# Graph layer on one core: POOL issues gathers for two groups in one run, two PSUM banks each for first layer and sums

## The chip, the cores and the metric

The kernel runs on one core of a Trainium2 chip. The metric is the device time of one launch in microseconds (us), the median of several runs. Instructions stand on the core's engines: PE (TensorE), DVE (VectorE), ACT (ScalarE), POOL (GpSimd) and SP (SyncE, which only issues transfers). Each engine takes its own instructions in order; engines wait for one another by semaphores.

## The reference

A graph layer on 3125 nodes with 160 features (64 scalars, 32 vectors of 3) and 53,125 edges sorted by target. Cut to what is computed:

```
h  = relu(layernorm(x))                                   # (3125, 160)
xs = h[:, :64] @ W1_s / 8 ; xv = vectors of h @ W1_v      # the "table", one row of 160 per node
w  = silu(edge_embed @ fc_w1 + fc_b1) @ fc_w2 + fc_b2     # (53125, 192) weights of each edge
m  = w * table[src], combined with the 4 numbers sh of each edge   # (53125, 96 + 96*3)
agg = segment_sum(m, dst)                                 # sum over the edges of each target node
out = agg @ W2 + h @ Wsc ; gate with silu ; x + h + gated
```

## The kernel before, in words

**Tiles.** 128 edges are a tile, four tiles a group of 512 edges; there are 104 groups, and the loops go by turns of four groups (26 turns, i; the group's place in its turn is the slot u, 0 to 3; group number q = 4 i + u). 125 nodes are a node tile; 25 of them.

**First stage** (up to about 44 us): layer norm of the nodes, the table written to DRAM, indices prepared. It is not touched, except for the number of small index loads.

**Second stage** ("passes", L513 on): for each group
- SP loads the embeddings of the edges (L517 to L521);
- POOL issues one indirect DMA per tile, which gathers 128 rows of the table into `gath` (L561 to L575). `gath` has four slots of four tiles. Before group q it waits until the products of group q - 4 are made (`p_prod`, the slot is free) and until the weights of group q - 2 are done (`p_w`);
- PE multiplies the first layer (`hidden`, L879, into `hid_ps`, half of bank 0), ACT applies silu to it (L606) and copies the biases into the PSUM banks of the weights ("seed", L636), PE adds the second layer to them (`weights`, L895; banks 2 to 5, two per parity of the group);
- DVE multiplies weights by gathered rows (`products`, L710) and forms the selectors `S` (L703); PE multiplies products by selectors, 20 matmuls of a group (`scatter`, L913), into `out_ps`, bank 6; DVE adds the four windows of 12 nodes to the running sums `agg` (`add_windows`, L746). Since `out_ps` is one bank, a scatter waits until the sums of the group before are added (`p_agg`, L919).

Group q passes through PE in a skewed order (`step`, L952): first layer of q, weights of q - 1, scatter of q - 2.

**Tiles that POOL doesn't gather.** From turn 1 on, the last tile of slot 3 is computed from gathered raw rows of x: DVE normalises them (`raw_rows`, L800), PE transposes and multiplies (L888 to L892), ACT copies into `gath` (L629). In the last turns one more tile of slot 1 (NS = 5 turns) and one of slot 2 (NA = 2 turns) are fetched row by row, one DMA of 640 bytes per edge, on the queues of SP (28 rows per turn, L528) and ACT (12 per turn, L662); ACT copies them into `gath` (L612, L617).

**Node tiles.** From turn 3 on each turn finishes a node tile: ACT copies its sums (L588), PE multiplies by the output weights (`node_tile`, L945, six matmuls into `o_ps`, bank 7), ACT applies silu (L598), DVE gates and adds the input (L772, L766, L778), SP stores. `last` (L838) handles the last group tile by tile.

The order on each engine is written out by hand; nothing is reordered by a scheduler. PE loops over turns 4 to 24 and has the rest unrolled; the other engines unroll more.

Of the kernel before, what the change touches and what calls it, by code (L numbers as in the profile page):

```python
# [46 lines left out]
NS, ROWS = 5, 28  # L47
SLOW_FROM = NI - NS
NA, ACT_ROWS = 2, 12
# [8 lines left out]
def build(nc, x, src_raw, src_t, src_q, dst_t, dst_q, sh_t, emb_t, w1s, w1v, fc1, fb1, fc2, fb2, w2s, w2v, wscs, wscv, out):  # L58
    ctx = ExitStack()
    with ctx:  # L60
# [345 lines left out]
        def node_pe(pe):  # L406
# [4 lines left out]
            for t in range(NN + 2):  # L411
# [7 lines left out]
                if t >= 2:  # L419
# [4 lines left out]
                    if u >= 6:  # L424
# [29 lines left out]
        p_emb = [sem(f"p_emb{u}") for u in range(SLOTS)]  # L454
# [8 lines left out]
        n_cols, n_ps, n_act, n_xh, n_gate, n_res, n_out = (  # L463
            sem("n_" + n) for n in ("cols", "ps", "act", "xh", "gate", "res", "out"))
        pass_sems = p_emb + p_gath + p_last + p_slow + [p_rstat, p_rmv, p_rstd, p_rinv, p_rsub, p_rh, p_prime, p_seed, p_M, p_hidps, p_hid, p_w, p_prod, p_S, p_out, p_agg, p_win,
                                      n_cols, n_ps, n_act, n_xh, n_gate, n_res, n_out]

        hid_ps = ps[:, 0, 0:2 * TE]
# [21 lines left out]
        def out_ps(q):  # L490
            bank = 0 if isinstance(q, int) and q == NQ - 2 else 6
            return ps[:, bank, 0:QT * WIN * AC].rearrange("p (j n c) -> p j n c", j=QT, c=AC)


        def last_ps(j):
            lo = WIN * AC * (j % 2) * (j < 2)
            return ps[:, (2, 2, 3, 6)[j], lo:lo + WIN * AC].rearrange("p (n c) -> p n c", c=AC)


        o_ps = [ps[0:NTN, 7, 0:WN], ps[0:NTN, 7, 0:WN], ps[0:NTN, 1, 0:WN]]  # L500
# [12 lines left out]
        def passes():  # L513
            with nc.Block() as block:
                @block.sync
                def _(sp):
                    def step(i, u):  # L517
                        q = i * SLOTS + u
                        if not (isinstance(i, int) and i == 0):
                            sp.wait_ge(p_hidps, q - SLOTS + 1)  # L520
                        sp.dma_start(emb[0:2 * NB, u, :], emb_t[:, bass.ds(q * 2 * TE, 2 * TE)]).then_inc(p_emb[u], 16)  # L521
# [13 lines left out]
                    for i in range(NI):  # L535
                        n0 = ROWS * (i - 1)
                        n1 = min(n0 + ROWS, NS * TE)
                        for u in range(SLOTS):
                            step(i, u)
# [42 lines left out]
                def _(act):  # L582
# [18 lines left out]
                    def step(i, u, tile=None):  # L601
# [4 lines left out]
                        ins = nc.scalar.activation(hid[:, u % 2, :, :].rearrange("p g e -> p (g e)"), hid_ps, ACT.Silu,  # L606
# [17 lines left out]
                        if with_raw and u == 1:  # L624
                            ins = nc.scalar.copy(hrT[:, :, :], rawT_ps)
# [60 lines left out]
                def _(dve):  # L686
# [59 lines left out]
                    def add_windows(q, u, cols, more=True):  # L746

                        dve.wait_ge(p_out, q + 1)
                        for j in range(QT):
                            if more and j == 0:  # L750
                                matches(q + 2)
                            if more and j == 1:
                                selectors(q + 2, u)
                            if not (isinstance(q, int) and q == 0 and j == 0):
                                dve.wait_ge(p_agg, q * QT + j)
                            a = agg[:, bass.ds(cols[j], WIN * AC)]
                            nc.vector.tensor_tensor(a, out_ps(q)[:, j, :, :].rearrange("p n c -> p (n c)"), a,  # L757
# [8 lines left out]
                    def with_input(t):  # L766
                        if not (isinstance(t, int) and (t == 0 or of(t))):
                            dve.wait_ge(n_res, t)
                        nc.vector.scalar_tensor_tensor(xh[of(t)][:, :], z_flat[:, bass.ds(t * D, D)], 0.0,
                                                       x_flat[:, bass.ds(t * D, D)], ALU.max, ALU.add).then_inc(n_xh, 1)  # L770
# [7 lines left out]
                    def residual(t):  # L778
                        dve.wait_ge(n_xh, t + 1)
# [31 lines left out]
                    def step(i, u, tile=None):  # L811
# [4 lines left out]
                        else:  # L816
# [3 lines left out]
                            add_windows(q - 2, u, cols)  # L820
                        if isinstance(i, int) and q == NQ - 1:
                            return last(tile)
                        products(i, q, u)
                        if tile is not None:
                            if u == 1:
                                with_input(tile)
                            if u == 2:
                                gated(tile)
                        if u == 2 and not (isinstance(i, int) and (i < RAW_FROM - 1 or i + 1 >= RAW_TO)):

                            if not (isinstance(i, int) and i < RAW_FROM):
                                dve.wait_ge(p_hidps, q)
# [200 lines left out]
```

## Time and profile before

| | |
|---|---|
| median of 3 runs | 537.33 us (537.1 to 538.13) |
| profiled execution | 535.79 us, its span 534.1 us |
| mean granted clock of TensorE | 0.947 |
| busy: PE, DVE, ACT, POOL | 466.7, 358.2, 204.3, 389.5 us |
| gathers of the table on POOL | 384, busy 364.6 us |
| DMA | 44.07 MB, mean 83 GB/s |

The span runs from the first instruction to the last; the 1.7 us between it and the execution's time lie around it. Busy time counts an engine's own instructions; waits, and the issuing of transfers from SP and ACT, are not in it. The idle time noted at an instruction is that of its engine just before it, with what ended it. A granted clock of 1.00 is the full 2.4 GHz, 0.50 is 1.2 GHz.

### The profile page before, as it was taken

The page shows a single profiled execution, that of the slowest core. Times are in us where ns is not written, and L with a number is a line of the kernel's source. Part 1 is how long each engine was busy: PE and PEld are TensorE (multiplying, and loading weights), DVE is VectorE, ACT ScalarE, POOL GpSimd, SP SyncE. Part 2 cuts the span into 40 slices and gives each one's busy share as a digit, 9 for nine tenths or more (in the row PEclk, how much of TensorE's full clock was granted, in tenths as well). Part 3 has the DMA queues.
Part 4 walks back from the last instruction along what each step waited for, and adds up shares of the span by engine and source line. Part 5 has one row for each costly group of instructions (what it writes and reads, how often), then busy time and mean ns, then how long its engine had stood idle before and what let it go on. Part 6 is the DMA issues. An engine that isn't in the chain of part 4 may idle for free.

```text
span 534.1 us, 18179 instructions
## 1 busy us (share of the span) xinstructions
PE 466.7 (87%) x5423; PEld 349.3 (65%) x5423; DVE 358.2 (67%) x1235; ACT 204.3 (38%) x420; POOL 389.5 (73%) x421
## 2 busy tenths in 40 slices
PE   7945698889899889988998998998989989999996
PEld 6923566667567656765765676676667657776775
DVE  7976776665676566676666766756766765677675
ACT  4834433343343333433343343433433443444441
POOL 7777377777777777777777777777777777777770
PEclk9986899899899889999998998998998999999997
DMA  9942122222222222322222222222223223222221
GB/s 217 276 125 72 36 76 71 72 72 77 78 75 72 78 77 69 79 72 74 79 73 78 73 75 77 73 75 78 78 69 78 77 68 82 74 77 72 75 72 31
DMA packets 36407, 44.07 MB, mean 83 GB/s; under 512 B 10609, under 2 KB 29597, under 8 KB 36357
## 3 DMA queue, kind: packets, MB, share of 16 engines
q0 software_dynamic: 19584, 33.45, 23.4%
q1 hardware_dynamic: 15851, 9.89, 7.1%
q10 hardware_dynamic: 922, 0.24, 0.2%
q14 instruction: 39, 0.32, 0.2%
q8 instruction: 11, 0.18, 0.1%
HBM read 39.54 MB, written 4.00 MB: 82 GB/s over the span
## 4 chain that ended last, share of the span: by engine, by line
PE 48%; DVE 17%; POOL 14%; issue 11%; DMA 7%; DVEq 2%; ACT 0%; SPq 0%; ACTq 0%; POOLq 0%
PE ps L899 15%; POOL gath L573 14%; PE ps L909 9%; PE ps L886 7%; DMA gath<-table,src_sb 6%; PE ps L904 6%; DVE P L719 4%; DVE agg L757 3%; PE ps L941 2%; PE ps L905 2%; PE ps L934 1%; DVE agg L396 1%; DVE P L714 1%; PE ps L892 1%; DVE stats L297 1%
## 5 line engine op out<-in xcount | busy, mean ns | idle before, releaser
L573 POOL DMA_INDIRECT gath<-table,src_sb x384 | 364.6, 949 | 124.0 <-issue 104.8
L909 PE MATMUL ps<-S,P 128*64 128x24 f32 x2496 | 167.9, 219 | 0.0
L899 PE MATMUL ps<-fc_sb,hid 128*128 128x384 f32 x416 | 161.3, 513 | 0.0
L909 PEld LDWEIGHTS ps<-S,P 128*64 128x64 f32 x2496 | 156.7, 140 | 0.0
L904 PE MATMUL ps<-S,P 128*64 128x36 f32 x832 | 117.0, 235 | 44.5 <-DVE agg L757 44.4
L904 PEld LDWEIGHTS ps<-S,P 128*64 128x64 f32 x832 | 80.7, 136 | 104.9 <-DVE agg L757 67.6
L714 DVE TENSOR_TENSOR P<-ps,gath 128x512 f32<-128x512 f32 x103 | 71.2, 691 | 115.8 <-PE ps L899 63.3
L606 ACT ACTIVATE hid<-ps,fb_sb 128x256 f32<-128x256 f32 x104 | 49.2, 473 | 184.3 <-PE ps L886 109.7
L905 PE MATMUL ps<-S,P 128*64 128x12 f32 x832 | 107.5, 207 | 0.0
L757 DVE TENSOR_TENSOR agg<-ps,agg 128x48 f32 x412 | 84.6, 205 | 29.8 <-DVE agg L757 5.0
L719 DVE TENSOR_TENSOR P<-ps,gath 128x384 f32<-128x384 f32 x206 | 104.3, 548 | 0.0
L899 PEld LDWEIGHTS ps<-fc_sb,hid 128*128 128x128 f32 x416 | 80.8, 204 | 34.2 <-issue 6.1
L886 PE MATMUL ps<-emb,fc_sb 128*128 128x256 f32 x208 | 77.5, 457 | 11.8 <-ACT hid L606 11.8
L636 ACT COPY ps<-fb_sb 128x768 f32<-128x768 f32 x104 | 83.9, 806 | 8.0 <-DVE P L719 8.0
L905 PEld LDWEIGHTS ps<-S,P 128*64 128x64 f32 x832 | 82.6, 139 | 0.0
L886 PEld LDWEIGHTS ps<-emb,fc_sb 128*128 128x128 f32 x208 | 33.5, 202 | 16.4 <-issue 13.1
L588 ACT COPY aggT<-agg 128x500 f32<-128x500 f32 x24 | 27.0, 1124 | 34.4 <-DVE agg L757 34.4
L705 DVE TENSOR_TENSOR S<-M,sh_sb 128x192 f32<-128x192 f32 x104 | 37.3, 359 | 0.7
L598 ACT ACTIVATE gates<-ps 125x32 f32<-125x32 f32 x25 | 4.9, 197 | 77.0 <-PE ps L941 68.8
L699 DVE TENSOR_TENSOR M<-iota,dstrel 128x48 f32<-128x48 f32 x104 | 21.4, 206 | 11.2 <-issue 7.1
L228 POOL DMA_INDIRECT raw<-x,raw_i x24 | 23.2, 967 | 7.3 <-issue 7.0
L941 PE MATMUL ps<-wo_v,aggT 96*125 96x32 f32 x144 | 18.4, 264 | 0.0
(122 smaller groups left out, 352.2 us busy)
## 6 DMA issues: line engine op xcount, KB each, us to landing
slow<-table SPq DMA_DIRECT2D x645, 0.6 KB
gath<-table,src_sb POOLq DMA_INDIRECT x384, 2.5
slow<-table ACTq DMA_DIRECT2D x256, 0.6 KB
out<-res SPq DMA_DIRECT2D x24, 78.1 KB
x_sb<-x SPq DMA_DIRECT2D x5, 350.0 KB
emb<-emb_t SPq DMA_DIRECT2D x104, 16.0 KB
table<-prod SPq DMA_DIRECT2D x3, 420.0 KB
sh_sb<-sh_t SPq DMA_DIRECT2D x1, 840.0 KB
```

What stands on the lines that cost most here:

```text
L573: nc.gpsimd.indirect_dma_start(gath[:, u, j, :], None, table, bass.IndirectOffsetOnAxis(ap=src_sb[:, t:t + 1], axis=0)).then_inc(arrived, 16)
L606: ins = nc.scalar.activation(hid[:, u % 2, :, :].rearrange("p g e -> p (g e)"), hid_ps, ACT.Silu, bias=fb1_sb[:, 0:1])
L636: nc.scalar.copy(w_ps(u)[:, :, 0:WN], fb2_sb[:, :].unsqueeze(1).broadcast_to([128, QT, WN])).then_inc(p_seed, 1)
L705: nc.vector.tensor_tensor(S[:, u % 2, :, :, :], M[:, :, :].unsqueeze(3).broadcast_to([128, QT, WIN, 4]), sh_sb[:, bass.ds(q * QT, QT), :]. ...
L714: nc.vector.tensor_tensor(pu[:, :, 0:128].rearrange("p j (a m) -> p j a m", a=2), w[:, :, 0:128].rearrange("p j (a m) -> p j a m", a=2), g ...
L719: ins = nc.vector.tensor_tensor(pu[:, :, 128:PC].rearrange("p j (c a m) -> p j c a m", c=NC, a=2)[:, :, :, a, :], w[:, :, lo:lo + V0].unsq ...
L757: nc.vector.tensor_tensor(a, out_ps(q)[:, j, :, :].rearrange("p n c -> p (n c)"), a, ALU.add).then_inc(p_agg, 1)
L886: ins = nc.tensor.matmul(hid_ps, fc1_sb[:, :], emb[:, u, :], start=True, stop=True)
L899: ins = nc.tensor.matmul(w_ps(u)[:, 2 * g:2 * g + 2, 0:WN], hid[:, u % 2, g, :], fc2_sb[:, :, :], start=False, stop=True, skip_group_check ...
L904: nc.tensor.matmul(oj[0:64, :, 0:3], pj[:, 64:128], sj[:, :, 1:4], start=True, stop=True)
L905: nc.tensor.matmul(oj[0:64, :, 3], pj[:, 0:64], sj[:, :, 0], start=True, stop=True)
L909: ins = nc.tensor.matmul(oj[64:128, :, c:4:3 - c], pj[:, lo:lo + 64], sj[:, :, 0:2 + c:1 + c], start=(c == 0), stop=(c == NC - 1), skip_gr ...
```

## The change

1. **POOL.** Waits stand only before even groups, for two groups at once: the products of groups q - 4 and q - 3, and the weights of group q - 1 (before: q - 2). The gathers of two groups then go out in one run.
2. **First layer.** `hid_ps` alternates between banks 0 and 1, and PE computes the first layer one group earlier: that of q + 1, the weights of q - 1, the scatter of q - 2. The raw rows' pieces move with it, from slot 1 to slot 0, and on DVE from slot 2 to slot 0.
3. **Sums.** `out_ps` alternates between banks 6 and 7; a scatter waits for the sums of the group before last. The node tile's output stays in bank 7, beside the sums of slots 1 and 3: so DVE waits for the node tile's gates (`n_act`) before the first sum of slot 1, and PE for the gating (`n_gate`) before the scatter of slot 3. The gating moves from slot 2 to slot 1.
4. **Row fetches.** 6 and 3 tiles instead of 5 and 2, at 32 and 18 rows per turn instead of 28 and 12.
5. **Embeddings** are loaded for two groups in one DMA. At the end, the inputs of the last two node tiles are prepared a turn earlier (on a semaphore of their own), and `last` takes the sums of group 101 and the first products ahead of a residual.

On POOL at the start of the pass, before (groups 0 to 3, then groups 4 and 5):

```order
L573 DMA gath<-table,src_sb 128x160 [waits s_tabw]
L573 DMA gath<-table,src_sb 128x160 x15
L573 DMA gath<-table,src_sb 128x160 [waits p_w,p_prod]
L573 DMA gath<-table,src_sb 128x160 x3
L573 DMA gath<-table,src_sb 128x160 [waits p_w,p_prod]
L573 DMA gath<-table,src_sb 128x160 x3
```

and now (groups 0 to 3, then 4 and 5 in one run, then 6 and 7):

```order
L575 DMA gath<-table,src_sb 128x160 [waits s_tabw]
L575 DMA gath<-table,src_sb 128x160 x15
L575 DMA gath<-table,src_sb 128x160 [waits p_w,p_prod]
L575 DMA gath<-table,src_sb 128x160 x7
L575 DMA gath<-table,src_sb 128x160 [waits p_w,p_prod]
L575 DMA gath<-table,src_sb 128x160 x6
```

The wait ahead of group 5 is gone, and group 4's asks for more.

On PE at the start of the pass, before (the x_sb matmuls only fill banks; fc1 is the first layer, fc2 the weights, the first row on S the scatter of group 0):

```order
L876 MATMUL ps<-x_sb 128x448 x2
L886 MATMUL ps<-emb,fc1_sb 128x256
L876 MATMUL ps<-x_sb 128x448 x2
L886 MATMUL ps<-emb,fc1_sb 128x256
L899 MATMUL ps<-fc2_sb,hid 128x2x192 x2
L886 MATMUL ps<-emb,fc1_sb 128x256
L899 MATMUL ps<-fc2_sb,hid 128x2x192 x2
L904 MATMUL ps<-S,P 64x12x3
```

and now:

```order
L894 MATMUL ps<-emb,fc1_sb 128x256
L884 MATMUL ps<-x_sb 128x448 x2
L894 MATMUL ps<-emb,fc1_sb 128x256
L884 MATMUL ps<-x_sb 128x448 x2
L894 MATMUL ps<-emb,fc1_sb 128x256
L907 MATMUL ps<-fc2_sb,hid 128x2x192 x2
L894 MATMUL ps<-emb,fc1_sb 128x256
L907 MATMUL ps<-fc2_sb,hid 128x2x192 x2
L912 MATMUL ps<-S,P 64x12x3
```

Four first layers stand ahead of the first scatter instead of three.

On DVE at the start of the pass, before (products of group 0, moments of the raw rows, matches and selectors, products of group 1):

```order
L714 TENSOR_TENSOR P<-ps,gath 128x4x128 [waits p_w,p_gath0]
L719 TENSOR_TENSOR P<-ps,gath 128x4x3x32 x2
L787 BN_STATS raw_stats<-raw 128x6 [waits s_raw2]
L787 BN_STATS raw_stats<-raw 128x6 x5
L790 BN_AGGR raw_mv<-raw_stats 128x2 [waits p_rstat]
L790 BN_AGGR raw_mv<-raw_stats 128x2 x5
L699 TENSOR_TENSOR M<-iota,dstrel 128x48 [waits p_S]
L705 TENSOR_TENSOR S<-M,sh_sb 128x192 [waits p_M]
L714 TENSOR_TENSOR P<-ps,gath 128x4x128 [waits p_w,p_gath1]
```

and now:

```order
L716 TENSOR_TENSOR P<-ps,gath 128x4x128 [waits p_w,p_gath0]
L721 TENSOR_TENSOR P<-ps,gath 128x4x3x32 x2
L811 TENSOR_TENSOR hr<-raw,raw_mean 128x160
L815 SCALAR_TENSOR_TENSOR hr<-hr,raw_rstd 128x160 [waits p_rsub]
L795 BN_STATS raw_stats<-raw 128x6 [waits s_raw2]
L795 BN_STATS raw_stats<-raw 128x6 x5
L798 BN_AGGR raw_mv<-raw_stats 128x2 [waits p_rstat]
L798 BN_AGGR raw_mv<-raw_stats 128x2 x5
L701 TENSOR_TENSOR M<-iota,dstrel 128x48 [waits p_S]
L707 TENSOR_TENSOR S<-M,sh_sb 128x192 [waits p_M]
L716 TENSOR_TENSOR P<-ps,gath 128x4x128 [waits p_w,p_gath1]
```

The raw row's two instructions have moved ahead of group 1's products; before, they came after those of group 2.

The diff, cut to its core:

```diff
-NS, ROWS = 5, 28
+NS, ROWS = 6, 32
-NA, ACT_ROWS = 2, 12
+NA, ACT_ROWS = 3, 18
...
-        hid_ps = ps[:, 0, 0:2 * TE]
+        def hid_ps(u):
+            return ps[:, u % 2, 0:2 * TE]
...
-        def out_ps(q):
-            bank = 0 if isinstance(q, int) and q == NQ - 2 else 6
-            return ps[:, bank, 0:QT * WIN * AC].rearrange("p (j n c) -> p j n c", j=QT, c=AC)
+        def out_ps(u):
+            return ps[:, 6 + u % 2, 0:QT * WIN * AC].rearrange("p (j n c) -> p j n c", j=QT, c=AC)
...
-        o_ps = [ps[0:NTN, 7, 0:WN], ps[0:NTN, 7, 0:WN], ps[0:NTN, 1, 0:WN]]
+        o_ps = [ps[0:NTN, 7, 2 * TE:2 * TE + WN], ps[0:NTN, 1, 0:WN], ps[0:NTN, 0, 0:WN]]
...
-                    def step(i, u):
+                    def embeddings(i, u):
                         q = i * SLOTS + u
-                        if not (isinstance(i, int) and i == 0):
-                            sp.wait_ge(p_hidps, q - SLOTS + 1)
-                        sp.dma_start(emb[0:2 * NB, u, :], emb_t[:, bass.ds(q * 2 * TE, 2 * TE)]).then_inc(p_emb[u], 16)
+                        if i > 0:
+                            sp.wait_ge(p_hidps, q - SLOTS + 2)
+                        sp.dma_start(emb[0:2 * NB, u:u + 2, :], emb_t[:, q * 2 * TE:(q + 2) * 2 * TE].rearrange(
+                            "p (u e) -> p u e", u=2)).then_inc(p_emb[u // 2], 16)
...
-                        if q >= SLOTS:
-                            pool.wait_ge(p_prod, q - SLOTS + 1)
-                            pool.wait_ge(p_w, q - 1)
+                        if q >= SLOTS and q % 2 == 0:
+                            pool.wait_ge(p_prod, q - SLOTS + 2)
+                            pool.wait_ge(p_w, q)
...
+                            if tile is not None and j == 0:
+                                dve.wait_ge(n_act, tile + 1)
...
                         if tile is not None:
                             if u == 1:
+                                gated(tile)
                                 with_input(tile)
-                            if u == 2:
-                                gated(tile)
-                        if u == 2 and not (isinstance(i, int) and (i < RAW_FROM - 1 or i + 1 >= RAW_TO)):
+                        if u == 0 and not (isinstance(i, int) and (i < RAW_FROM - 1 or i + 1 >= RAW_TO)):
...
+                            if u == 3 and isinstance(i, int) and i == NI - 2:
+                                with_input(NN - 2)
+                                with_input(NN - 1)
-                    def last(tile):
-
+                    def last(tile, u, third):
+                        cols, rest = columns(NQ - 2), columns(NQ - 1)
+                        add_windows(NQ - 3, u, third)
+                        last_products(0)
                         residual(tile)
-                        last_products(0)
-                        with_input(NN - 2)
                         last_products(1)
-                        with_input(NN - 1)
...
-                        if not (isinstance(q, int) and q < 1):
-                            pe.wait_ge(p_hid, q)
-                        ins = nc.tensor.matmul(hid_ps, fc1_sb[:, :], emb[:, u, :], start=True, stop=True)
+                        pe.wait_ge(p_emb[u // 2], (i + 1) * 16)
+                        if not (isinstance(q, int) and q < 2):
+                            pe.wait_ge(p_hid, q - 1)
+                        ins = nc.tensor.matmul(hid_ps(u), fc1_sb[:, :], emb[:, u, :], start=True, stop=True)
...
-                        if isinstance(q, int) and q == NQ - 2:
-                            pe.wait_ge(p_hid, NQ)
-                        elif not (isinstance(q, int) and q < 1):
-                            pe.wait_ge(p_agg, q * QT)
+                        if not (isinstance(q, int) and q < 2):
+                            pe.wait_ge(p_agg, (q - 1) * QT)
...
-                        hidden(i, q, u)
+                        if u < SLOTS - 1:
+                            hidden(i, q + 1, u + 1)
+                        elif not (isinstance(i, int) and i == NI - 1):
+                            hidden(i + 1, q + 1, 0)
                         if not (first and u < 1):
                             weights(q - 1, u - 1)
                         if not (first and u < 2):
+                            if tile is not None and u == 3:
+                                pe.wait_ge(n_gate, tile + 1)
                             scatter(q - 2, u)
```

## Rows read from the trace of the kernel before

**Rows 1.** The page, part 1: busy us of each engine, share of the span, instructions.
```profile
PE 466.7 (87%) x5423; PEld 349.3 (65%) x5423; DVE 358.2 (67%) x1235; ACT 204.3 (38%) x420; POOL 389.5 (73%) x421
```

**Rows 2.** The page, part 5: the gathers; busy us, mean ns, idle before them.
```profile
L573 POOL DMA_INDIRECT gath<-table,src_sb x384 | 364.6, 949 | 124.0 <-issue 104.8
```

**Rows 3.** POOL in order of time: start us, duration us, operation, [idle before].
```profile
52.22 0.95 POOL L573 DMA_INDIRECT gath<-table,src_sb  x1 [0.30 <-issue]
56.22 0.94 POOL L573 DMA_INDIRECT gath<-table,src_sb  x1 [3.06 <-DVE P L719]
...
65.43 0.94 POOL L573 DMA_INDIRECT gath<-table,src_sb  x1 [4.52 <-PE ps L899]
...
520.66 0.95 POOL L573 DMA_INDIRECT gath<-table,src_sb  x1 [0.30 <-issue]
```

**Rows 4.** PE in order of time, start of the pass.
```profile
59.52 0.22 PE L904 MATMUL ps<-S,P 128*64 128x36 f32 x1 [4.07 <-DVE agg L757]
```

**Rows 5.** The chain that ended last: start us, us, what; before the second restart.
```profile
62.57 2.08 PE ps L899 x4
```

**Rows 6.** DVE in order of time, start of the pass.
```profile
51.72 1.45 DVE L787 BATCH_NORM_STATS2 raw_stats<-raw 128x6 f32<-128x160 f32 x6
...
54.11 0.69 DVE L714 TENSOR_TENSOR P<-ps,gath 128x512 f32<-128x512 f32 x1
...
55.64 1.45 DVE L787 BATCH_NORM_STATS2 raw_stats<-raw 128x6 f32<-128x160 f32 x6
...
60.81 0.32 DVE L803 TENSOR_TENSOR hr<-raw,raw_mean 128x160 f32<-128x160 f32 x1
61.16 0.33 DVE L807 SCALAR_TENSOR_TENSOR hr<-hr,raw_rstd 128x160 f32<-128x160 f32 x1
```

**Rows 7.** PE in order of time, one turn of the loop.
```profile
213.71 0.25 PE L904 MATMUL ps<-S,P 128*64 128x36 f32 x1 [0.98 <-DVE agg L757]
...
215.23 0.70 PE L886 MATMUL ps<-emb,fc_sb 128*128 128x256 f32 x2
...
215.98 1.46 PE L899 MATMUL ps<-fc_sb,hid 128*128 128x384 f32 x4
...
218.89 0.46 PE L934 MATMUL ps<-w_s,hTt 96*125 96x96 f32 x2
...
220.22 0.68 PE L886 MATMUL ps<-emb,fc_sb 128*128 128x256 f32 x2
...
221.49 1.48 PE L899 MATMUL ps<-fc_sb,hid 128*128 128x384 f32 x4
...
224.42 0.70 PE L886 MATMUL ps<-emb,fc_sb 128*128 128x256 f32 x2
...
227.92 0.70 PE L886 MATMUL ps<-emb,fc_sb 128*128 128x256 f32 x2
```

**Rows 8.** The chain that ended last: gathers on their way.
```profile
187.14 3.36 DMA gath<-table,src_sb
...
513.17 2.57 DMA gath<-table,src_sb
```

**Rows 9.** PE in order of time, the longest idle time of another turn.
```profile
250.85 0.25 PE L904 MATMUL ps<-S,P 128*64 128x36 f32 x1 [2.52 <-DVE agg L757]
```

**Rows 10.** Stretches: length us, busy us of each engine (instructions), granted clock, DMA.
```profile
252.00:254.00 2.00, 2.00 (x16) 1.61 (x14) 1.45 (x6) 0.25 (x1) 1.39 (x3) 0.50 0.26 70
...
496.65:515.40 18.75, 18.75 (x221) 13.91 (x220) 13.13 (x47) 8.62 (x20) 14.26 (x15) 1.00 0.27 73
```

**Rows 11.** ACT in order of time: three row fetches issued.
```profile
308.26 1.24 ACTq L662 DMA_DIRECT2D slow<-table  x3
```

**Rows 12.** DVE in order of time, the end.
```profile
520.97 0.28 DVE L776 TENSOR_TENSOR res<-ps,gates 125x96 f32<-125x96 f32 x1
...
524.09 1.23 DVE L757 TENSOR_TENSOR agg<-ps,agg 128x48 f32 x4
```

**Rows 13.** ACT in order of time, the end.
```profile
523.57 0.40 ACT L590 COPY hTt<-hT 96x250 f32<-96x250 f32 x1
```

More of the change, by code:

```diff
@@ L453, in build @@
         res = [sb(f"res{k}", [NTN, D]) for k in range(3)]
-        p_emb = [sem(f"p_emb{u}") for u in range(SLOTS)]
+        p_emb = [sem(f"p_emb{h}") for h in range(SLOTS // 2)]
         p_gath = [sem(f"p_gath{u}") for u in range(SLOTS)]
@@ L462, in build @@
         p_prime, p_seed, p_M = (sem("p_" + n) for n in ("prime", "seed", "M"))
[L463 to L464 removed]
+        n_cols, n_ps, n_act, n_xh, n_xlast, n_gate, n_res, n_out = (
+            sem("n_" + n) for n in ("cols", "ps", "act", "xh", "xlast", "gate", "res", "out"))
         pass_sems = p_emb + p_gath + p_last + p_slow + [p_rstat, p_rmv, p_rstd, p_rinv, p_rsub, p_rh, p_prime, p_seed, p_M, p_hidps, p_hid, p_w, p_prod, p_S, p_out, p_agg, p_win,
[L466 to L468 removed]
+                                      n_cols, n_ps, n_act, n_xh, n_xlast, n_gate, n_res, n_out]
+        def hid_ps(u):
+            return ps[:, u % 2, 0:2 * TE]
         rawT_ps = ps[0:VD, 0, 2 * TE:4 * TE].rearrange("p (a n) -> p a n", a=2)
@@ L538, in _ @@
                         for u in range(SLOTS):
-                            step(i, u)
+                            if u % 2 == 0:
+                                embeddings(i, u)
                             if i == 1 and u == 0:
@@ L605, in step @@
                             act.wait_ge(p_w, q - 1)
-                        ins = nc.scalar.activation(hid[:, u % 2, :, :].rearrange("p g e -> p (g e)"), hid_ps, ACT.Silu,
+                        ins = nc.scalar.activation(hid[:, u % 2, :, :].rearrange("p g e -> p (g e)"), hid_ps(u), ACT.Silu,
                                                    bias=fb1_sb[:, 0:1])
@@ L623, in step @@
                         with_raw = RAW_FROM <= i < RAW_TO
-                        if with_raw and u == 1:
+                        if with_raw and u == 0:
                             ins = nc.scalar.copy(hrT[:, :, :], rawT_ps)
@@ L744, in columns, with add_windows @@
                             max_val=(N - 1) * AC, skip_runtime_bounds_check_because="base is clamped to [0, N)")[1]
-                    def add_windows(q, u, cols, more=True):
+                    def add_windows(q, u, cols, more=True, tile=None):
                         dve.wait_ge(p_out, q + 1)
@@ L769, in with_input @@
                         nc.vector.scalar_tensor_tensor(xh[of(t)][:, :], z_flat[:, bass.ds(t * D, D)], 0.0,
-                                                       x_flat[:, bass.ds(t * D, D)], ALU.max, ALU.add).then_inc(n_xh, 1)
+                                                       x_flat[:, bass.ds(t * D, D)], ALU.max, ALU.add).then_inc(
+                                                           n_xlast if of(t) else n_xh, 1)
                     def gated(t):
@@ L778, in residual @@
                     def residual(t):
-                        dve.wait_ge(n_xh, t + 1)
+                        if of(t):
+                            dve.wait_ge(n_xlast, of(t))
+                        else:
+                            dve.wait_ge(n_xh, t + 1)
                         dve.wait_ge(n_gate, t + 1)
@@ L819, in step @@
                                 dve.wait_ge(n_cols, tile + 1)
-                            add_windows(q - 2, u, cols)
-                        if isinstance(i, int) and q == NQ - 1:
-                            return last(tile)
+                            if isinstance(i, int) and q == NQ - 1:
+                                return last(tile, u, cols)
+                            add_windows(q - 2, u, cols, tile=tile if u == 1 else None)
                         products(i, q, u)
@@ L948, in node_tile @@
                             pe.wait_ge(n_gate, t)
-                        own_part(o_ps[0], hTt[:, 0, :], hTt[:, 1, :])
-                        sums_part(o_ps[0], [aggT[:, k, :] for k in range(AC)])
+                        own_part(o_ps[of(t)], hTt[:, 0, :], hTt[:, 1, :])
+                        sums_part(o_ps[of(t)], [aggT[:, k, :] for k in range(AC)])
                     def step(i, u, tile=None):
@@ L961, in step @@
                             node_tile(tile)
+                    hidden(0, 0, 0)
                     for i in range(LEAD + 1):
@@ L968, in _ @@
                             step(i, u, i - LEAD if i >= LEAD else None)
-                    with pe.Fori(LEAD + 1, RAW_TO) as i:
+                    with pe.Fori(LEAD + 1, RAW_TO - 1) as i:
                         for u in range(SLOTS):
                             step(i, u, i - LEAD)
-                    for u in range(SLOTS):
-                        step(RAW_TO, u, RAW_TO - LEAD)
+                    for i in range(RAW_TO - 1, NI):
+                        for u in range(SLOTS):
+                            step(i, u, i - LEAD)
                     weights(NQ - 1, SLOTS - 1)
```

14 lines of the change are left out of this document (6 added, 8 removed).

## Prediction

> **What bounds the kernel now.** The shares of busy time come first, and they mislead: PE 87%, POOL 73% [rows 1]. The costliest groups come next: the 384 gathers on POOL are 949 ns each, and of the 124.0 us that POOL sat idle before them 104.8 us are "issue", time in which it waited for nothing [rows 2]. So I read POOL in order of time. From 65.43 us to 520.66 us 364 gathers start, one every (520.66 - 65.43) / 363 = 1.254 us [rows 3]; that is the 0.95 us of a gather and the 0.30 us between two, so there is no room for a wait. The reader is to see that POOL is full for 456 of 534 us. Two real waits stand ahead of that, 3.06 and 4.52 us [rows 3]. PE in order of time is the cross-check: one turn of four groups takes it 3.66 (215.23 to 218.89) + 1.33 + 4.20 + 3.50, and 3.50 again for the fourth group, 16.2 us [rows 7], while a turn of 15 gathers takes POOL 18.8 us. PE's busy time is stretched by waits and by the clock. So the time is: when POOL starts its unbroken run, plus the gathers left times 1.254, plus what follows the last one.
>
> **Where POOL's unbroken run starts.** Before, group 4's four gathers are issued from 56.22 us on, and group 5 waits until 65.43 for the weights of group 3 (p_w, 4) [rows 3]. The gathers from group 5 on are 364; counted with group 4's four, the run might as well have begun at 65.43 - 5.02 = 60.4. After, groups 4 and 5 form one run and wait for that same weights(3), so the first wait becomes longer and the question is when weights(3) ends. Before, it ended at 62.57 + 2.08 = 64.65 [rows 5], because scatter(1) had stood 4.07 us for the sums of group 0 to leave the one bank [rows 4], and PE came back slower (2.08 against 1.48 us [rows 5, 7]). After, scatter(1) has a bank of its own and waits for products(1) alone. Those end at 55.64 before [rows 6]; the two instructions for the raw row (60.81 to 61.49, 0.68 us [rows 6]) now stand ahead of them on DVE, so 56.3. PE's pieces, from start to start: scatter 1.52 (213.71 to 215.23), first layer with the raw rows' product 1.27, weights 4.20 - 1.27 - 1.52 = 1.41 (1.48 to their own end), plain first layer 3.50 - 1.52 - 1.41 = 0.57, with transposes 0.75 [rows 7]. So 56.4 + 1.52 + 0.57 + 1.48 = 60.0. From the end of the weights to POOL's gather took 65.43 - 64.65 = 0.78 [rows 3, 5]. POOL restarts at 60.8. Bounds: 60.1 if the raw row finds room, 64.3 if PE runs all three pieces at half speed. I take 60.8, since PE now idles only 0.8 us there, nearest to the 0.98 us of [rows 7], after which no step was longer.
>
> **How many gathers are left.** Two more tiles come by row fetches, so 382 gathers in all and 382 - 16 = 366 after the restart. The last one starts at 60.8 + 365 x 1.254 = 518.5 instead of 520.66: -2.1 us. By parts: the two tiles give -2.5, the start +0.4.
>
> **Do the new waits open gaps?** A run now waits for the weights of the group just in front, and behind that wait stand 6 to 8 gathers. I count from the run's start, t = 0; the gather before it landed 2.57 us after its own start [rows 8], so at 1.3; products take 1.53 (54.11 to 55.64 [rows 6]).
> Run of slots 0 and 1 (8 gathers, 10.0 us): weights(slot 1) must be done when it ends. Slot 2's products of the turn before are ready at -0.9; PE follows with scatter, first layer with the raw product, weights and reaches 3.4; slot 3's products are ready at 2.9, so PE goes straight on: scatter 1.52, node tile 1.33, first layer 0.57, weights 1.48 [rows 7], 8.3. Margin 1.7; 0.45 from turn 20 on, where the run is 7 gathers, 8.75 us.
> Run of slots 2 and 3 (8.75 us): slot 1's products are ready at 2.9; the gating instruction (0.28 [rows 12]), on which the scatter into bank 7 now waits, makes it 3.3; scatter, first layer, weights: 6.9. Margin 1.9; 0.6 from turn 23 on (7.5 us).
> So no gap as long as each piece takes what it took. A late landing, 3.36 us in place of 2.57 [rows 8], uses 0.8 of that: only the late runs could lose 0.2 to 0.4 each. I put 0.5 us in the sum; the bounds are 0 and the 10 us of the first rival.
>
> **What else moves.** DVE now waits for the gates of the node tile before the sums that precede products(slot 1); behind that wait stand these sums and products. The node tile ends at 6.3, ACT's two gates shortly after, and DVE is at slot 0's products until 7.9: nothing. Row fetches: 6 more per turn on ACT at 1.24 / 3 = 0.41 us [rows 11], 2.5 us, and 4 more on SP; ACT is busy 38% [rows 1]. The tightest place is slot 1, where five fetches instead of three follow the gates, so the seed for weights(slot 2) may come 0.8 us later; PE would then be ready for slot 1's scatter at 12.8 instead of 12.0, and that waits for its products until 13.3 anyway. From turn 22 on ACT has none. SP's last rows are issued in turn 24 and used in turn 25. Paired loads of the embeddings are asked for at least three groups ahead: nothing.
>
> The Trainium skill (Perfetto Trace Analysis, DMA Optimizations) warns that DMAs under 2 KB carry a significant overhead each, and these row fetches are 640 bytes. By that rule 256 more of them would be a loss; the row on ACT prices them at 0.41 us on queues that have room, and the sum keeps its -2.5 for the two tiles.
>
> **The end.** From the last run's start to the end of the kernel stands the same chain: sums of group 101, the copy of its columns on ACT (to 523.97), then the sums of 102 at 524.09 [rows 12, 13], the last products and sums. The gating at 520.97 no longer stands ahead of it, 0.2 to 0.3 us; the inputs and the residual leave this stretch too, but DVE waits there anyway. I take -0.3; bounds 0 and -1.
>
> **Sum.** -2.1 + 0.5 - 0.3 = -1.9 us against the profiled execution, 535.79 us, whose span is 534.1: 533.9. The median of the runs is 537.33, 1.5 us above it; the forecast is made on the median: 535.4 us. Its own range is -3.6 to -1.1: 533.7 to 536.2.
>
> **Rivals.**
> 1. Slower: the short leash. Place: the wait for weights(slot 1) at the start of the run of slots 2 and 3. PE's idle time changes shape: before, one wait of about 1.0 or 2.5 us per turn [rows 7, 9]; after, by the reckoning above, 1.3 us before slot 1's scatter (12.0 to 13.3) and 1.1 before slot 2's. After the 2.52 us wait at 250.85 the granted clock stood at 0.50, that is 1.2 GHz, in 252 to 254 us [rows 9, 10]; after the 0.98 us it did not fall [rows 7]. If two waits of 1.1 to 1.3 us bring it down each turn for some 3 us, the chain of 8.3 becomes 9.8, and with 0.78 for POOL to start 10.5: 0.5 us in each of 17 turns and 0.3 in six, 10 us, 545. If in every second turn, 540. It decides from 3.5 us of gaps on. For it: nothing gives PE less to wait for while POOL is the bound. Against: each wait is shorter than the one that cost the clock. Chance 0.14.
> The Trainium skill (TensorE: Matmul & The Clock Gate, A second HAM failure mode: psum-queue depth-cycling) tells of a kernel whose short idle times between groups, as it cycled through PSUM banks, made the clock swing between its two levels. By that rule this rival would be the likeliest case; no row of this trace shows it for a wait as short as 1.0 us.
> 2. Also slower: weights(3) is not earlier (PE slow there, or work in front of it that I don't see), POOL restarts at 65.4, and 366 gathers from there end 2.5 us later, less 0.3: 539.5. Chance 0.08.
> 3. No change: the end is set by PE. In 496.65 to 515.40 PE is busy for all 18.75 us at granted clock 1.00 [rows 10], and the last turns have 13 gathers, 16.3 us, against PE's 16.2. If PE can't follow, what is saved there is waited for again: the end's -0.3 and some tenths are left, -0.6: 536.7. For it: that full stretch. Against: the wait for the sums of the group before, which is part of it, goes. Chance 0.22.
>
> **How the numbers follow.** Forecast 0.56, rivals 0.14, 0.08 and 0.22. About 0.2%, 1.1 us, can be told from no change. Faster: 0.56; same: rival 3, 0.22; slower: rivals 1 and 2, 0.22. The range reaches below for 0.4 us of a better end and above into the milder cases of rivals 1 and 2: 533.3 to 539.0.
>
> **What would show it.** Right: POOL's first wait ends near 60.8 and is the only one over 0.5 us; 366 gathers at 1.25 us follow; the last starts near 519; PE has no wait of 4 us at 59, and two of 1.1 to 1.3 us per turn. Wrong: waits on PE's weights in front of every second run, granted clock near 0.5 in part of each turn, or a restart after 62.5.

## The result and the profile after

The changed kernel takes 597.5 us (median of 10 runs, 581.53 to 614.2), the kernel before in the same job 537.76 us (536.9 to 539.79). The ratio is 1.0858, 95% interval 1.0814 to 1.0903; it compares the three quickest of the changed kernel's runs, and the scatter of the others is part of what follows. Forecast were 535.4 us, 533.3 to 539.0: wrong in sign and far outside the range.

The page of after: busy times, the row of the gathers, and TensorE's granted clock in 40 slices (tenths).

```profile
PE 527.1 (88%) x5423; PEld 386.4 (65%) x5423; DVE 357.3 (60%) x1235; ACT 206.5 (35%) x422; POOL 386.8 (65%) x419
L575 POOL DMA_INDIRECT gath<-table,src_sb x382 | 361.8, 947 | 187.3 <-issue 110.1
PEclk9967988778997889777799877779978958679995
```

Against [rows 1, 2]: the gathers cost POOL the same, but it sits idle 187.3 us before them instead of 124.0, and PE is "busy" 60 us longer for the same matmuls, because its clock is down. The waits of after say on whom POOL waits (us in total, times, longest):

```profile
POOL gath L575 <- issue: 110.1, 360, 0.5
POOL gath L575 <- PE ps L907: 76.6, 21, 8.7
```

L907 is the second layer, the weights. The first of these 21 waits is the restart that the prediction worked out (start us, us, operation, [idle before]):

```profile
60.62 0.94 POOL L575 DMA_INDIRECT gath<-table,src_sb  x1 [7.46 <-PE ps L907]
```

From there to the last gather's start at 581.09 stand 366 gathers, one every (581.09 - 60.62) / 365 = 1.426 us in place of 1.254 [rows 3]. The gathers are no longer on the mean (947 ns, before 949); 365 x (1.426 - 1.254) = 62.8 us are waits. Against the kernel before, the last gather starts 581.09 - 520.66 = 60.4 us later, and what follows it takes 596.9 - 581.09 = 15.8 us in place of 534.1 - 520.66 = 13.4: together the 62.8 us by which the span grew.

**One turn.** POOL in order of time, from the run of turn 11's slots 2 and 3 to that of turn 12's; between them the eight gathers of slots 0 and 1 (290.40 to 299.15):

```profile
281.66 0.94 POOL L575 DMA_INDIRECT gath<-table,src_sb  x1 [2.49 <-PE ps L907]
...
289.16 0.94 POOL L575 DMA_INDIRECT gath<-table,src_sb  x1 [0.30 <-issue]
...
299.15 1.08 POOL L575 DMA_INDIRECT gath<-table,src_sb  x1 [0.30 <-issue]
302.70 0.94 POOL L575 DMA_INDIRECT gath<-table,src_sb  x1 [2.47 <-PE ps L907]
```

PE in the same turn: the scatter of slot 2, then first layers (L894) and weights (L907), of which the last row is weights(slot 1), for which POOL waits (scatters and node tile between them left out):

```profile
289.77 0.24 PE L912 MATMUL ps<-S,P 128*64 128x36 f32 x1 [1.79 <-DVE P L721]
...
291.88 1.22 PE L894 MATMUL ps<-emb,fc_sb 128*128 128x256 f32 x2
294.18 2.82 PE L907 MATMUL ps<-fc_sb,hid 128*128 128x384 f32 x4
...
299.95 0.68 PE L894 MATMUL ps<-emb,fc_sb 128*128 128x256 f32 x2
300.47 1.45 PE L907 MATMUL ps<-fc_sb,hid 128*128 128x384 f32 x4
```

Stretches of it (length, busy us of PE, PEld, DVE, ACT, POOL, granted clock, DMA):

```profile
289.16:290.66 1.50, 0.89 (x26) 0.90 (x27) 1.35 (x7) 0.80 (x1) 1.20 (x2) 0.95 0.21 56
290.66:292.16 1.50, 1.50 (x19) 1.45 (x17) 0.72 (x3) 1.09 (x2) 1.20 (x2) 0.50 0.31 82
...
295.16:296.66 1.50, 1.50 (x3) 0.39 (x2) 0.00 (x0) 0.00 (x0) 0.95 (x2) 0.50 0.30 83
296.66:298.16 1.50, 1.50 (x35) 1.23 (x35) 1.05 (x2) 0.73 (x2) 1.20 (x2) 0.77 0.23 57
298.16:299.66 1.50, 1.50 (x24) 1.47 (x20) 1.13 (x4) 0.45 (x1) 1.20 (x2) 1.00 0.29 80
```

Read as a ring: POOL stood 2.49 us before its run at 281.66 where 0.30 is usual, so it began 2.2 us late and slot 2's gathers landed late; PE idled 1.79 us before that slot's scatter; right behind it the granted clock stood at 0.50 (1.2 GHz) for some 6 us; weights took 2.82 us in place of 1.46; weights(slot 1) ended at 301.92 instead of the 298.7 that the reckoning at full clock gives (8.3 us behind the run's start at 290.40); POOL, whose run had ended, started 0.78 us later, at 302.70, late again by 2.2.

Most turns hand their delay on in this way, but not all: in turns 6, 9, 13 and 18 PE had idled 1.72 to 1.77 us behind a late run as well, and the clock stayed at 1.00. Turn 9 beside turn 12, from slot 2's scatter to the end of weights(slot 1), and the scatter and POOL in turn 9:

```profile
225.69:234.73 9.04, 9.04 (x110) 6.90 (x112) 5.84 (x20) 3.57 (x7) 6.91 (x8) 1.00 0.29 80
289.77:301.92 12.15, 12.15 (x110) 8.75 (x111) 7.40 (x26) 3.57 (x7) 8.03 (x9) 0.72 0.27 73
```

```profile
225.69 0.24 PE L912 MATMUL ps<-S,P 128*64 128x36 f32 x1 [1.75 <-DVE P L721]
```

```profile
226.36 0.95 POOL L575 DMA_INDIRECT gath<-table,src_sb  x1 [0.30 <-issue]
...
236.37 0.95 POOL L575 DMA_INDIRECT gath<-table,src_sb  x1 [0.30 <-issue]
```

The same 110 matmuls take 9.04 us at full clock and 12.15 in turn 12. At full clock weights(slot 1) ended 234.73 - 226.36 = 8.4 us behind the run's start, as reckoned, and POOL didn't wait. So it is mainly the clock that passes the delay on. Nor does it take a late run to begin: behind that on-time turn the clock fell after a wait of 1.11 us at 244.47, and POOL stood 5.89 us in turn 10.

The ring closes for the first time in turn 3, from an ordinary wait. PE's scatter, PE's stretch and POOL's next run there:

```profile
97.61 0.25 PE L912 MATMUL ps<-S,P 128*64 128x36 f32 x1 [1.50 <-DVE P L721]
```

```profile
97.50:99.00 1.50, 1.39 (x40) 1.39 (x40) 1.10 (x7) 0.91 (x2) 1.20 (x2) 1.00 0.38 111
99.00:113.00 14.00, 14.00 (x74) 9.61 (x74) 6.12 (x20) 4.12 (x9) 6.93 (x8) 0.51 0.20 52
```

```profile
113.76 0.94 POOL L575 DMA_INDIRECT gath<-table,src_sb  x1 [5.70 <-PE ps L907]
```

### The profile page after: what moved, and what is told of

Its sections match the earlier page's. It is cut to its first block, busy times and chain, and to the rows that moved or that the text cites. A ratio compares the mean times of both kernels' runs of the same rounds, so it can differ in the third digit from the quotient of the medians.

```text
span 596.9 us, 18827 instructions
## 1 busy us (share of the span) xinstructions
PE 527.1 (88%) x5423; PEld 386.4 (65%) x5423; DVE 357.3 (60%) x1235; ACT 206.5 (35%) x422; POOL 386.8 (65%) x419
## 4 chain that ended last, share of the span: by engine, by line
PE 50%; POOL 16%; issue 12%; DVE 10%; DMA 8%; DVEq 1%; ACT 1%; ACTq 1%; SPq 0%; POOLq 0%
PE ps L907 16%; POOL gath L575 16%; PE ps L917 9%; PE ps L894 7%; DMA gath<-table,src_sb 7%; PE ps L912 5%; DVE P L721 3%; PE ps L947 3%; PE ps L913 2%; PE ps L900 2%; PE ps L899 2%; PE ps L940 2%; DVE agg L396 1%; PE ps L945 1%; DVE stats L297 1%
## 5 line engine op out<-in xcount | busy, mean ns | idle before, releaser
L575 POOL DMA_INDIRECT gath<-table,src_sb x382 | 361.8, 947 | 187.3 <-issue 110.1
L907 PE MATMUL ps<-fc_sb,hid 128*128 128x384 f32 x416 | 184.9, 575 | 0.3
L917 PE MATMUL ps<-S,P 128*64 128x24 f32 x2496 | 181.4, 226 | 0.0
L917 PEld LDWEIGHTS ps<-S,P 128*64 128x64 f32 x2496 | 170.2, 150 | 0.0
L912 PE MATMUL ps<-S,P 128*64 128x36 f32 x832 | 124.9, 245 | 46.8 <-DVE P L721 43.5
L912 PEld LDWEIGHTS ps<-S,P 128*64 128x64 f32 x832 | 86.7, 146 | 117.6 <-issue 77.5
L907 PEld LDWEIGHTS ps<-fc_sb,hid 128*128 128x128 f32 x416 | 88.4, 224 | 41.4 <-issue 16.9
L761 DVE TENSOR_TENSOR agg<-ps,agg 128x48 f32 x412 | 84.3, 205 | 49.5 <-ACT res L601 21.1
L913 PE MATMUL ps<-S,P 128*64 128x12 f32 x832 | 113.1, 214 | 0.0
L894 PE MATMUL ps<-emb,fc_sb 128*128 128x256 f32 x208 | 84.6, 494 | 14.3 <-ACT hid L608 10.6
L913 PEld LDWEIGHTS ps<-S,P 128*64 128x64 f32 x832 | 89.6, 150 | 0.0
L894 PEld LDWEIGHTS ps<-emb,fc_sb 128*128 128x128 f32 x208 | 36.1, 216 | 20.2 <-issue 9.9
L947 PE MATMUL ps<-wo_v,aggT 96*125 96x32 f32 x144 | 21.9, 293 | 0.0
```

The lines of the kernel that those rows point to most:

```text
L575: nc.gpsimd.indirect_dma_start(gath[:, u, j, :], None, table, bass.IndirectOffsetOnAxis(ap=src_sb[:, t:t + 1], axis=0)).then_inc(arrived, 16)
L761: nc.vector.tensor_tensor(a, out_ps(u)[:, j, :, :].rearrange("p n c -> p (n c)"), a, ALU.add).then_inc(p_agg, 1)
L894: ins = nc.tensor.matmul(hid_ps(u), fc1_sb[:, :], emb[:, u, :], start=True, stop=True)
L907: ins = nc.tensor.matmul(w_ps(u)[:, 2 * g:2 * g + 2, 0:WN], hid[:, u % 2, g, :], fc2_sb[:, :, :], start=False, stop=True, skip_group_check ...
L912: nc.tensor.matmul(oj[0:64, :, 0:3], pj[:, 64:128], sj[:, :, 1:4], start=True, stop=True)
L913: nc.tensor.matmul(oj[0:64, :, 3], pj[:, 0:64], sj[:, :, 0], start=True, stop=True)
```

## The experiments

"Stalls" is POOL's idle time before gathers beyond 0.30 us each, in the profiled run; that of e4 is the longest of its four, 619.51 us. Ratios are to the kernel before on the same chip; where no interval stands they are those of the medians. The "leash" is how far POOL may run ahead of PE: which group's weights it waits for.

| | median us | ratio (95%) | clock | stalls us |
|---|---|---|---|---|
| before (in the five jobs) | 537.67 to 538.58 | 1 | 0.947 | 7.0 |
| changed kernel | 597.5 | 1.0858 (1.0814 to 1.0903) | 0.846 | 71.0 |
| e1 own waits | 534.2 | 0.9927 (0.9893 to 0.9962) | 0.938 | 4.9 |
| e2 short waits on before | 653.38 | 653.38 / 538.58 = 1.213 | 0.857 | 121.3 |
| e3 busy PE | 556.47 | 1.026 (1.0176 to 1.0344) | 0.945 | 31.0 |
| e4 rows back | 599.46 | 599.46 / 538.58 = 1.113 | 0.811 | 92.1 |
| e5 pairs, longer leash | 533.97 | 0.9925 (0.9895 to 0.9955) | 0.940 | 5.3 |
| e6 no wait on weights | 527.46 | 0.9815 (0.9795 to 0.9836) | 0.924 | 0 |
| e7 rows on before | 537.76 | 0.9995 (0.9968 to 1.0022) | 0.934 | 10.8 |
| e8 before, no wait on weights | 530.13 | 0.9883 (0.9844 to 0.9922) | 0.947 | 0 |
| e9 e6 again | 529.69 | 0.9832 (0.9815 to 0.985) | 0.929 | 0 |
| e10 e6, rows back | 533.62 | 0.9911 (0.9878 to 0.9945) | 0.931 | 0 |
| e11 pairs, no wait on weights | 533.4 | 0.9917 (0.9889 to 0.9944) | 0.919 | 3.1 |
| e12 before, two edits | 528.36 | 0.9838 (0.9812 to 0.9864) | 0.947 | 0.9 |

**e1.** The changed kernel with POOL's waits of before:

```diff
-                        if q >= SLOTS and q % 2 == 0:
-                            pool.wait_ge(p_prod, q - SLOTS + 2)
-                            pool.wait_ge(p_w, q)
+                        if q >= SLOTS:
+                            pool.wait_ge(p_prod, q - SLOTS + 1)
+                            pool.wait_ge(p_w, q - 1)
```

> The changed kernel with POOL's waits put back as they were before: ahead of every group, for the products of group q - 4 and the weights of group q - 2. All else stays (two banks each, bank 7 shared, 6+3 tiles by rows, reordered steps). Theory A (short leash and clock): POOL's wait for the weights of the group in front ties POOL to PE; PE's wait for late products costs the granted clock, the slow stretch delays those weights, POOL stalls, the products are late again. With the old waits the loop is open: POOL runs without a gap over 0.5 us from group 5 on, mean granted clock 0.94 or more, 528 to 536 us (382 gathers x 1.254 us; group 4 starts near 56, group 5 no longer waits for more than a few tenths). Theory B (the shared bank 7: DVE waits 21 us for the gates, PE for the gating) and theory C (six more row fetches per turn on ACT delay seed and first layer): still above 570 us, since both are left in.

Faster than before by 0.7%. With these waits back the loss is gone, though the shared bank 7, the new orders and the extra row fetches are all still in.

**e2.** The reverse edit on the kernel before, nothing else changed.

> The kernel before with POOL's waits of the change alone: two groups in one run, ahead of it the products of groups q - 4 and q - 3 and the weights of group q - 1. Theory A: this alone makes it slow, 570 us or more, stalls of 2 us or more ahead of the runs of slots 2 and 3 in most turns, mean granted clock 0.90 or less. Theories B and C: none of their parts are in it, so 537 to 541 us (only the start, where groups 4 and 5 go out together).

The waits alone do the harm, without second banks or new orders, and more of it than in the changed kernel (653 against 597.5 us): with these waits, the other parts of the change help. POOL in the middle of it; from turn 8 on every turn has such a row at slot 2, of 3.1 to 6.7 us, and turns 1 to 8 have one at slot 0:

```profile
300.83 0.95 POOL L573 DMA_INDIRECT gath<-table,src_sb  x1 [5.39 <-PE ps L899]
```

**e3.** The changed kernel, PE given matmuls to do that nothing uses, in its step of slot 0, before the scatter there, which is that of slot 2's group (the one that idled 1.79 us): three per turn in turns 2 to 19, two in turns 20 to 23.

```diff
+                        if warm and u == 0:
+                            pe.wait_ge(p_hid, q + 1)
+                            for _ in range(warm):
+                                nc.tensor.matmul(ps[:, 0, 0:2 * TE], x_flat[:, 0:128], x_flat[:, 0:2 * TE], start=True, stop=True)
```

> The changed kernel with three extra matmuls (first layer's size, 0.53 us each, into a part of bank 0 that is free then) in PE's slot 0 ahead of the scatter, from turn 2 to 19, two in turns 20 to 24: they fill the 1.1 to 2.0 us in which PE waits there for products. Theory A, with the clock as a link that the loop can't do without: granted clock 0.97 or more in turns 4 to 19, no stall of POOL over 0.5 us there, 530 to 545 us. If the leash is too short at full clock already (my reckoning of 8.3 us against 10 wrong), or under B and C: the clock rises but POOL still stalls 2 us per turn, 570 us or more.

Two thirds of the loss go. A stretch where the clock holds, one at the end where it doesn't, and POOL in each:

```profile
300.00:340.00 40.00, 36.96 (x429) 27.90 (x430) 25.03 (x83) 14.13 (x31) 29.65 (x32) 1.00 0.30 74
...
480.00:500.00 20.00, 18.30 (x157) 13.92 (x157) 10.70 (x39) 6.74 (x15) 11.33 (x12) 0.70 0.26 63
```

```profile
324.45 0.94 POOL L575 DMA_INDIRECT gath<-table,src_sb  x1 [1.17 <-PE ps L907]
...
502.62 0.94 POOL L575 DMA_INDIRECT gath<-table,src_sb  x1 [7.93 <-PE ps L907]
```

Stalls up to 1.9 us in turns 2 to 19 are more than was expected (none over 0.5). Those of 1.8 and 1.9 us, at 170.49, 285.92 and 401.85, stand behind stretches at 0.50 to 0.59. At clock 1.00 stalls of 0.4 to 1.2 us remain, in every second turn: the clock makes the leash expensive, but the margin of 1.7 us wasn't there in every turn at full clock either. Ahead of the first row shown, PE's first layer at 321.35 waited 0.97 us for ACT's silu of slot 1, and ACT issued row fetches until 320.72; weights(slot 1) ended 10.1 us behind the run's start. Turn 6 of the changed kernel has the same, a wait of 1.01 us, weights at 9.9 and a stall of 0.7. Turns 5, 9, 11, 13, 15 and 17 here, and 9 and 13 of the changed kernel, at full clock and without such a wait, ended them at 8.3 to 8.5. Why ACT is late only in every second turn wasn't tested.

**e4.** The changed kernel with `NS, ROWS = 5, 28` and `NA, ACT_ROWS = 2, 12`.

> The changed kernel with the row fetches put back to 5 and 2 tiles at 28 and 12 rows per turn. Theory C: ACT has its time back and the stalls go, 535 to 545 us. Theories A and B: still slow, within 2% of the changed kernel, 580 to 615 us.

No better: the row fetches have no part in the loss that shows.

**e5.** The changed kernel, runs of two groups kept, the leash one group longer:

```diff
-                            pool.wait_ge(p_w, q)
+                            pool.wait_ge(p_w, q - 1)
```

> The changed kernel, POOL still takes two groups in one run, but waits for the weights of the group one further back (slot 0's for the run of slots 2 and 3) beside the same products. Theory A (the short leash, fed by the clock): the weights asked for end one group, 4 to 5 us, earlier, more than the 2.5 us that POOL stood each turn, so the stalls go, POOL's run begins near 57 and the time is about 535.5 (533 to 541), as with POOL's own waits of before (534.2). Rival (that two groups go in one run is itself the harm: the products of the first group come in a bunch and PE gets longer waits): stalls or not, PE keeps its waits of 1.5 to 2 us, the granted clock stays near 0.85 to 0.9, and the time is over 550.

One number undoes the loss. That two groups go in one run isn't the harm; which weights are waited for decides.

**e6 and e9.** The changed kernel with no wait for weights, group by group:

```diff
-                        if q >= SLOTS and q % 2 == 0:
-                            pool.wait_ge(p_prod, q - SLOTS + 2)
-                            pool.wait_ge(p_w, q)
+                        if q >= SLOTS:
+                            pool.wait_ge(p_prod, q - SLOTS + 1)
```

> The changed kernel, POOL waits group by group for the products that free its slot, and for no weights. Theory A in full (POOL is the bound and every wait of it is lost): 366 gathers from 56.4 at 1.254 us, last one at 514.1, and the 13.4 us behind it: span 527.5, about 529. Rival (PE is the bound once POOL is ahead, so that what POOL wins it waits for at the slots): no better than the 534.2 of POOL's waits of before; waits on products appear in many turns. Second rival: POOL runs ahead, its gathers collide with row fetches and land later, 536 to 540.

> The changed kernel without POOL's wait for weights once more, on the chip on which the next two run, so that they can be compared: 527.5 as before (527 to 528.5).

The fastest here beside e12, both times some 1.7 to 1.9% below before; e9's median, on another chip, lies above the 527 to 528.5 expected. POOL's waits and two stretches of e6:

```profile
POOL gath L574 <- issue: 115.0, 377, 0.3
...
POOL gath L574 <- DVE P L720: 1.5, 5, 0.3
```

```profile
220.00:240.00 20.00, 18.71 (x155) 13.42 (x154) 10.68 (x33) 6.09 (x13) 15.12 (x17) 0.66 0.30 74
240.00:260.00 20.00, 20.00 (x252) 14.99 (x253) 15.66 (x53) 8.50 (x17) 15.13 (x17) 1.00 0.29 74
```

No wait is above 0.3 us, though the clock falls here as well (0.66): POOL is busy 15.12 us in the slow stretch and 15.13 in the fast one. The same drop of the clock that cost 3 us per turn is free when the gathers don't wait for PE. Between the two runs of it the last gather's start moves by 0.6 us only (512.31 and 512.94); what follows it took 525.9 - 512.31 = 13.6 and 529.8 - 512.94 = 16.9 us, at clock 0.64 and 0.53 from 515 us to the span's end. By these two profiles the tail still pays for the clock.

**e7.** The kernel before with the change's row fetches alone (the reverse of e4's edit).

> The kernel before with the change's row fetches alone (6 tiles on SP, 3 on ACT). By the prediction's term: two gathers tiles of the sum less, 2 x 1.254 = -2.5 us, 535.1. Rival: the 256 more row fetches cost ACT or SP what POOL saves, 537 to 539; or worse, the five fetches in ACT's slot 1 delay a seed, over 540.

Nothing is won. In its profiled run POOL's two first waits are 4.43 and 4.96 us in place of 3.06 and 4.52 [rows 3], and one of 1.75 us stands at 139.55, behind a stretch (130 to 140 us) at clock 0.60: the wait for weights takes back what the tiles give. Whether the extra fetches lengthen those waits or only the scatter of this start does, one profile doesn't tell.

**e8.** The kernel before without its wait for weights:

```diff
                         if q >= SLOTS:
                             pool.wait_ge(p_prod, q - SLOTS + 1)
-                            pool.wait_ge(p_w, q - 1)
```

> The kernel before, POOL without its wait for weights. By the reading that POOL's unbroken run sets the time: 368 gathers from 56.22, last one at 516.4 in place of 520.66, -4.2 us: about 533.4. Rival: PE, with one bank for the first layer and one for the sums, can't follow at the start; POOL then waits for products at about 65 instead, and nothing is won: 537.5.

More than the 4.2 us expected, since not only group 5's wait goes but group 4's too: 384 gathers run without a break from 33.43 to 514.28.

**e10.** e6 with e4's edit.

> The same with the row fetches of before (5 tiles on SP, 2 on ACT). If an unbroken POOL is all that counts, the two tiles are worth 2 x 1.254 us and the time is 530.0; and as this has all of the change's banks and orders on PE, DVE and ACT while POOL does what it does in the kernel before without the wait (530.1), the two must come out equal: the second banks are then worth nothing. Rival: the banks and the order of PE are worth something of their own in the end after the last gather: 529 or less. Second rival: the rows bring nothing here either, as on the kernel before: 527.5.

Beside e9 on the same chip the two tiles are worth 533.62 - 529.69 = 3.9 us; the last gather's start moves by 515.19 - 512.94 = 2.25, near the 2.5 of two gathers. And all of the change's banks and orders (e10, 0.9911) are no faster than the kernel before with the same POOL (e8, 0.9883).

**e11.** The changed kernel without its line `pool.wait_ge(p_w, q)`, runs of two kept.

> The changed kernel, POOL takes two groups in one run and waits for the products of the slots, for no weights. Theory A: products of the second of the two slots are ready about one group before the run ends, so only the first run waits (from 53.4 to some 57, 3.5 us) and the time is 527.5 + 3.5 = 531. Rival (two groups in one run are harmful as such): stalls in many turns, over 540.

One stall of 3.38 us at 56.60, none after it: that is what taking two groups in one run costs, 533.4 - 529.69 = 3.7 us beside e9 on the same chip.

**e12.** The kernel before with the edits of e7 and e8, and nothing else.

> The kernel before with two edits: no wait of POOL for weights, and the change's row fetches (6 and 3 tiles); none of the change's banks, orders or loads. If POOL's unbroken run sets the time, it is the 530.1 of the same without the rows less 2 x 1.254 us: 527.6, as with all of the change's other parts (527.5, 0.982 of the kernel before), and the second PSUM banks are worth nothing. Rival (the banks are worth something once PE is near its limit): 530 or more, POOL or the end waits on PE.

0.9838, inside the interval of e9 and at the edge of e6's. Two edits on the kernel before give all that the changed kernel gives without its wait; there the second PSUM banks show no worth.

## Why the prediction was wrong

- **What bounds the kernel: right.** POOL's unbroken run sets the time: wherever its waits go, the time follows (e6, e8, e10).
- **The restart: right.** 60.8 forecast, 60.62 measured; weights(3) ended at 59.84 (58.39 + 1.45), forecast 60.0.
- **366 gathers at 1.254: wrong by 62.6 us** (last start 581.1, forecast 518.5), all of it through the next step.
- **"Do the new waits open gaps?" is the step that failed.** It added pieces as they lasted at full clock and started the run on time. In the turn above the pieces are as forecast up to the scatter (289.77, 0.6 us before the run's start; forecast 0.9), then the weights that should end at 3.4 end at 6.6 (294.18 + 2.82 - 290.40). That is 3.2 us of half clock against a margin of 1.7. The reckoning itself was sound: at full clock, in turns 9 and 13, weights(slot 1) ended at 8.4 and 8.3, forecast 8.3. And it was of one turn: a late run was not carried into the next turn's wait.
- **Rival 1 had the place and the mechanism, not the size.** It was given 0.14 and 540 to 545 us. It let a half-clock stretch cost 1.5 us once per turn (3 us long); the stretch lasts 6 to 14 us, and where it came weights(slot 1) ended 11.2 to 16.3 us behind the run's start, 2.9 to 8.0 later than reckoned. The sentence against it, that each wait was shorter than the one that cost the clock before, fell too: waits of 1.50 us at 97.61 and of 1.11 at 244.47 did so. The trace of before could have told: its waits are not only about 1.0 or 2.5 us, and one of 1.66 us was followed by 0.50 (PE, then two stretches behind it):

```profile
194.90 0.25 PE L904 MATMUL ps<-S,P 128*64 128x36 f32 x1 [1.66 <-DVE agg L757]
```

```profile
196.40:198.00 1.60, 1.60 (x8) 1.15 (x7) 1.27 (x7) 0.55 (x2) 1.29 (x2) 0.73 0.33 88
198.00:200.00 2.00, 2.00 (x6) 0.62 (x6) 0.21 (x1) 0.88 (x2) 1.39 (x3) 0.50 0.31 88
```

Rival 1 was to decide from 3.5 us of gaps on; behind the restart stand 71.0 - 7.2 = 63.8.

- The Trainium skill (TensorE: Matmul & The Clock Gate, A second HAM failure mode: psum-queue depth-cycling) tells of short idle times between groups of matmuls that make the clock swing. The trace agrees with it in most turns: 1.50 and 1.79 us of idle, then 0.50. The prediction set it aside for want of a row and should have given it the larger chance.
- **The two tiles, -2.5 us:** not to be had on the kernel before (e7), to be had where POOL never waits (e10 against e9).
- **The end, -0.3: not had.** What follows the last gather took 15.8 us in place of 13.4, at clock 0.50 to 0.52 from 584 us on. In the nine profiles with the change's orders it takes 13.3 to 16.9 us, in the five with those of before 13.4 to 13.9.
- **ACT's part, costed at nothing:** at full clock, in turns 6 and 18, PE waited 1.0 us for a silu behind ACT's row fetches (see e3), and the margin went with it. Of the 62.6 us that is 1.3. The kernels with fewer row fetches, e4 and e10, have no such wait of 0.5 us or more in the loop, but neither has e11 with as many; its cause stays open.
- **DVE's wait for the node tile's gates, costed at nothing:** after has 21.1 us of it, in 15 waits. It wasn't tested by itself; e6 has it too (12.1 us before the same line) and is level with e12, which doesn't.
- **A misread row.** [Rows 3] name DVE's products for the wait before group 4; but two rows of before that the prediction didn't set side by side, the end of products(0) on DVE and weights(2) on PE, say otherwise:

```profile
50.79 1.01 DVE L719 TENSOR_TENSOR P<-ps,gath 128x384 f32<-128x384 f32 x2
```

```profile
53.99 1.45 PE L899 MATMUL ps<-fc_sb,hid 128*128 128x384 f32 x4
```

The products had ended at 51.80; weights(2) ended at 55.44, and POOL started 0.78 later, at 56.22. Both waits of before were for weights, 3.06 + 4.52 us, and e8 won most of them: its last gather starts 520.66 - 514.28 = 6.4 us earlier. The larger gain was in taking the wait out, not in moving it.

## What to carry to other kernels

When a producer that is the bound waits for a late stage of its own consumer, reckon the ring over several turns and with the consumer at its slow clock: a delay that returns in most turns is multiplied by them. Before moving such a wait, ask what data it guards; here the slot was guarded by the products alone, and dropping the wait for weights was worth 1.2% on the kernel before (e8) and took the changed one from 1.0858 to 0.9917 of it (e11). And for a wait on two semaphores, compare the ends of both with the start that followed.

## What the runs showed of the hardware

- An idle time of 1.50 us on TensorE was followed by 14 us at granted clock 0.51, one of 1.79 us by some 6 us at 0.50, one of 1.75 us (225.69) by 1.00, and one of 1.11 us (244.47) by 0.50: in these rows the length of an idle time tells neither whether the clock falls nor for how long.
- From the end of weights on PE to the start of the gather that waited for them took 0.78 us each time read: 59.84 to 60.62, 301.92 to 302.70, and 55.44 to 56.22 in the kernel before.
- With nothing to wait for, POOL issued 382 gathers one every (512.31 - 33.22) / 381 = 1.257 us, at either level of TensorE's clock.
